# Unread TensorE products ahead of and between the first scores of a gated attention and experts block, and GpSimd's constants reordered

### What is the reference?

```python
# B = 16 batches, TOK = 128 rows, D = 512; all float32
x = x + tanh(g_xattn) * xattn(layernorm(x), ctx, ctx)
x = x + tanh(g_ffn) * ffn(layernorm(x), ...)

def xattn(q, k, v):                       # 8 heads of 16 rows; the 512 columns are the positions
    qh, kh, vh = (t.reshape(b * 8, 16, 512) for t in (q, k, v))
    sm = softmax(einsum('bdm,bdn->bmn', qh, kh) / sqrt(16))
    return einsum('bmn,bcn->bcm', sm, vh).reshape(b, 128, 512)

def ffn(y):                               # 2048 rows, 16 experts of width 256, 4 per row, and a shared one of width 1408
    combine = top 4 of softmax(y @ w_router), renormalised
    moe = sum over e of combine[:, e] * ((silu(y @ w_gate[e]) * (y @ w_up[e])) @ w_down[e])
    shared = (silu(y @ w_sh_gate) * (y @ w_sh_up)) @ w_sh_down
    return moe + sigmoid(y @ w_sh_expert_gate) * shared
```

### What was edited?

GpSimd makes one extra power, of the constant 1e-5, ahead of the first batch's deviation, in the tile that this deviation then overwrites. It makes the second batch's deviation before it clears the value tiles, and not after, and waits for it; s_const counts to 10 instead of 9. TensorE, after its wait for s_const, makes 28 products of the upper keys with themselves into a bank of PSUM that is overwritten later (16, then 6 and 6 more behind two waits), two more after every unit of scores of group 0 and after the first two of group 1, four after the first turned maxima and values, and three after each of the next two units. Nobody reads any of them.

```diff
--- before.py
+++ after.py
@@ -527,16 +527,19 @@
             fix_rows(pool, 0)
             fix_rows(pool, 1)
             pool.wait_ge(s_const, 4)
+            pool.tensor_tensor(rstd[0][:, :], eps[:, :], expo[:, :], ALU.pow).then_inc(s_const, 1)
+            pool.wait_ge(s_const, 5)
             deviation(0, 0)
             pool.affine_select(out=ident[:, :], in_=ident[:, :], compare_op=ALU.not_equal, fill=1.0,
                                base=0, pattern=[[-1, P]], channel_multiplier=1).then_inc(s_const, 1)
+            deviation(1, 1)
+            pool.wait_ge(rstd_done, 2)
             for j in range(2):
 
                 pool.memset(v_t[j][:, :, :, :], 0.0).then_inc(s_const, 1)
-            pool.wait_ge(s_const, 7)
+            pool.wait_ge(s_const, 8)
             for j in range(2):
                 pool.memset(v_t[j][:, :, :, HD:HD + 1], 1.0).then_inc(s_const, 1)
-            deviation(1, 1)
             pool.wait_ge(xn_done, 2)
             fix_rows(pool, 2)
             fix_rows(pool, 3)
@@ -704,7 +707,7 @@
                 if has_late(s):
                     copy_yn(batch_late(s), bank_of_turned(s))
 
-            act.wait_ge(s_const, 9)
+            act.wait_ge(s_const, 10)
             values_and_maxima(0, 0, None, LAST % 3)
             slots(act, slot)
             copy_out(NG - 1)
@@ -834,7 +837,7 @@
 
         @block.tensor
         def _(pe):
-            pe.wait_ge(s_const, 9)
+            pe.wait_ge(s_const, 10)
 
             def scores(i, g, r, u, n_th):
 
@@ -998,16 +1001,31 @@
                         if has_late(s):
                             normed_t(batch_late(s), bank_of_turned(s), yn_done, batch_late(s) + 1)
 
+            def unread(times):
+
+                for _ in range(times):
+                    pe.matmul(sb_ps[:, 0, :], k_hi[0][:, 0:P], k_hi[0][:, :], start=True, stop=True)
+
+            pe.wait_ge(k_hi_done, 1)
+            unread(16)
+            pe.wait_ge(xn_done, 2)
+            unread(6)
+            pe.wait_ge(q_lo_done, 2)
+            unread(6)
             for u in range(8):
                 for half in range(2):
                     scores(0, 0, 0, u, half)
+                unread(2)
             for u in range(2):
                 for half in range(2):
                     scores(1, 1, 0, u, half)
+                unread(2)
             values_and_maxima(0, 0, 0, LAST % 3)
+            unread(4)
             for u in range(2, 4):
                 for half in range(2):
                     scores(1, 1, 0, u, half)
+                unread(3)
             pe.wait_ge(o_cleared, 1)
             slots(pe, slot)
             by_values(3, NG - 1, KC - 1)
```

### What does the profiler show before the change?

The page is one execution under the profiler, slowest core; times in us unless marked ns, Lnnn a source line. Parts: engine busy times, 40 slices in busy tenths (PEclk is TensorE's granted clock), DMA queues, the critical chain, the costliest instruction groups (busy, mean ns, idle before and its releaser), DMA issues.

```text
span 1123.4 us, 21490 instructions
## 1 busy us (share of the span) xinstructions
PE 1094.6 (97%) x5718; PEld 738.5 (66%) x5719; DVE 811.1 (72%) x1164; ACT 529.0 (47%) x1055; POOL 569.3 (51%) x624
## 2 busy tenths in 40 slices
PE   2999999999999999999999999999999999999998
PEld 1344444444444448887888878888888888878887
DVE  5799999999999329753443566666666666649887
ACT  1588888888888731111111144444444444421110
POOL 3235544554453313057668257665845756148762
PEclk9999999999999999999999999999999999999999
DMA  8667777777776029934564166667675676433665
GB/s 225 170 182 211 219 222 207 202 236 202 212 202 187 30 77 405 375 139 165 200 222 169 66 197 216 195 182 228 183 223 180 188 222 180 139 105 104 181 195 185
DMA packets 138864, 214.34 MB, mean 191 GB/s; under 512 B 16192, under 2 KB 61760, under 8 KB 138816
## 3 DMA queue, kind: packets, MB, share of 16 engines
q1 hardware_dynamic: 108062, 131.11, 39.5%
q0 software_dynamic: 18016, 61.88, 17.6%
q10 hardware_dynamic: 12738, 20.76, 5.5%
HBM read 117.48 MB, written 91.75 MB: 186 GB/s over the span
## 4 chain that ended last, share of the span: by engine, by line
PE 63%; DVE 0%; ACT 0%; issue 0%
PE score_ps L144 21%; PE score_ps L1763 19%; PE d_ps L1789 10%; PE d_ps L1720 8%; PE o_ps L1720 3%; PE d_ps L1777 1%; PE o_ps L1777 1%; PE o_ps L1672 0%; PE o_ps L1675 0%; DVE y_all L1526 0%; PE score_ps L1684 0%; DVE th L1618 0%; PE o_ps L1692 0%; DVE hid L1623 0%; PE o_ps L1691 0%; ACT th L1379 0%
## 5 line engine op out<-in xcount | busy, mean ns | idle before, releaser
L742 DVE TENSOR_REDUCE maxima<-score_ps 128x2 f32<-128x1024 f32 x256 | 302.4, 1216 | 25.9 <-PE score_ps L856 25.7
L689 ACT ACTIVATE probs<-sb_ps 128x512 f32<-128x512 f32 x512 | 270.3, 595 | 54.8 <-PE sb_ps L883 54.5
L144 PE MATMUL score_ps<-yn_t,w_split 128*128 128x512 f32 x1056 | 254.7, 398 | 0.0
L1763 PE MATMUL score_ps<-w_split,x_split 128*128 x948 | 246.9, 398 | 0.0
L144 PEld LDWEIGHTS score_ps<-yn_t,w_split 128*128 128x128 f32 x1056 | 197.1, 188 | 51.8 <-issue 5.6
L1763 PEld LDWEIGHTS score_ps<-w_split,x_split 128*128 128x128 f32 x948 | 172.2, 188 | 32.5
L856 PE MATMUL score_ps<-places,q_stack 48*128 48x512 f32 x512 | 167.4, 482 | 22.4 <-DMA q_stack<-q_dram 17.3
L883 PE MATMUL sb_ps<-q_stack,places 50*128 50x512 f32 x512 | 172.8, 444 | 0.8 <-ACT probs L689 0.7
L1221 POOL CAST w_split<-w_raw 128x1024 fp32r<-128x1024 f32 x63 | 66.9, 1062 | 180.5 <-POOLq L1321 107.3
L1226 POOL TENSOR_TENSOR w_split<-w_raw,w_split 128x1024 fp32r<-128x1024 f32 x63 | 153.3, 2433 | 4.1
L894 PE MATMUL o_ps<-probs,v_t 128*17 128x512 f32 x1024 | 137.4, 609 | 0.0
(11 more groups left out here) (158 smaller groups left out, 1181.8 us busy)
## 6 DMA issues: line engine op xcount, KB each, us to landing
xs_dram<-zero SPq DMA_DIRECT2D x1, 20224.0 KB, 58.7
res_dram<-stage ACTq DMA_DIRECT2D x79, 256.0 KB, 2.5
places<-k_dram SPq DMA_DIRECT2D x64, 192.0 KB, 3.5
q_stack<-q_dram SPq DMA_DIRECT2D x64, 192.0 KB, 4.0
stage<-xs_dram SPq DMA_DIRECT2D x160, 64.0 KB, 2.3
h_split<-xs_dram SPq DMA_DIRECT2D x156, 64.0 KB, 2.3
w_raw<-in_L_ffn_w_gate_dram POOLq DMA_DIRECT2D x16, 512.0 KB, 4.4
w_raw<-in_L_ffn_w_up_dram POOLq DMA_DIRECT2D x16, 512.0 KB, 6.8
```

Source lines behind the costliest of these rows:

```text
L144: mm = pe.matmul(dst[i], w[:, k, f * P:(f + 1) * P], self.yn_t[:, b, k, t * self.SPAN:(t + 1) * self.SPAN], start=(k == 0 and n == 0), sto ...
L689: act.activation(probs_of(s.q, c)[:, head(j)[2], :], sb_ps[:, bank_of_score(s, e), :], ACT.Exp, scale=SCALE).then_inc(exp_done, 1)
L742: dve.tensor_reduce(maxima[q % 2][:, :].rearrange("p (h u) -> p u h", u=8)[:, u, :], sa_ps[:, pair_of_unit(q, g, u), :, :], AX_X, ALU.max) ...
L1763: mm = pe.matmul(gu_ps[j], x_split[j][:, b, k, :], w_split[:, bass.ds(at + (a * 3 * ex.PIECE + k * 2 * FE), 2 * FE)], start=(n == 0), stop ...
```

### How fast was the old version?

| | before |
|---|---|
| time, median of 3 | 1123.96 us (1123.54 to 1124.72) |
| profiled execution, its own time | 1125.15 us |
| its span | 1123.4 us |
| granted TensorE clock, whole span | 1.00 |
| TensorE busy | 1094.6 us (97%) |
| VectorE busy | 811.1 us (72%) |
| ScalarE busy | 529.0 us (47%) |
| GpSimd busy | 569.3 us (51%) |
| clearing v_t (GpSimd), at 6.20 us | 0.98 us |
| its columns of ones, at 7.24 us | 0.32 us |
| next rows landed, VectorE idle before | 38.89 us, 1.20 us |

### What was predicted before the run?

VectorE's seventeen maxima were taken to set the pace first, then TensorE at half pace. A gain of 4.0 us less 0.5 to 1 for the later first score left about 3.2 us: 1120.8 us, range 1118.3 to 1125.2.

### What happened to the run time?

Run time stayed within half a per cent, up by 0.41%.

The changed kernel takes 1128.67 us in the median (1128.21 to 1128.96, six runs) and the kernel before 1123.77 us (1123.28 to 1124.72, six runs): 4.9 us slower, ratio 1.0041, 95% interval 1.0031 to 1.0052. The forecast was 1120.8 us and faster. The profiled execution after took 1128.85 us (span 1127.0), the one before 1125.15 us (span 1123.4), which was 1.4 us above its median. The two traces can therefore account for 3.6 us of the 4.9, and the starts in the trace before can be somewhat later than is usual for that kernel.

A forecast was written before the change was run, and what follows sets the result against it.

The forecast's parts named there:

- TensorE is at half pace until about 50 us.: Products with the values take 1.91 us at 37.77 us and 1.05 us at 52.88 us, so TensorE was taken as slow until then.
- Made dense early, the stretch from the first products with the values to the turned outputs loses 4.0 us.: From 37.77 to 54.52 us, full pace was to cut the steps from 16.75 to 12.72 us.
- 28 products take 8.5 us, and the scores start 2 us late.: Ahead of the first score: start at 11 us, ten products slow, scores at 19.5 us instead of 17.32.
- Of that some 1.2 us comes back, because VectorE waited for the next rows anyway.: At 38.89 us VectorE already waited for the next rows, so some 1.2 us of the late start was to return.
- Products between the scores, two per maximum, fit.: Between the scores: two unread products per maximum of 1.15 us were claimed to fit.
- The other side: Sparse first exponentials return TensorE to half pace, nothing won, about 1125.5 us; chances: within 0.2% 0.25, slower 0.12.

### Why was the prediction wrong?

**The main cause.** The unread products stand in TensorE's program ahead of scores that VectorE is waiting for, and almost nothing comes back for the delay: the first products with the values start 3.91 us later, and the steps from there to the turned outputs, which were to shorten by 4.0 us, shorten by 0.33. Taking the products away group by group gave these ratios to the kernel before: 1.0041 with all of them, 1.0021 without the ten behind the first turned maxima, 1.0019 with the 28 leading products alone, 0.9997 with none and only GpSimd's part. So the ten cost about 2.2 us, the twenty between the scores nothing that shows, the 28 about 2.5, and GpSimd's reordering gave 0.3. The split is rough, as each ratio is known to about 0.0012 (1.3 us) and not all were measured on one chip. By the medians the ten cost 2.6 us (1128.67 against 1126.10 us, different chips) and the 28 3.4 us (1126.61 against 1123.25 us, same chip). In the traces the turned outputs are 2.83 us earlier without the ten and 2.96 us earlier without the 28; about half a microsecond of each is a chance difference in GpSimd's first power, told below.

**"TensorE is at half pace until about 50 us."** Right. Two rows of the kernel before show the same kind of instruction, one score product of 512 columns, on either side:

```profile
46.62 0.79 PE L856 MATMUL score_ps<-places,q_stack 48*128 48x512 f32 x1
...
59.15 0.49 PE L856 MATMUL score_ps<-places,q_stack 48*128 48x512 f32 x1
```

The granted clock in its windows reads 1.00 from the start all the same. The Trainium skill, "TensorE: Matmul & The Clock Gate", What's actually happening, says that the slow clock is the default and activity releases it. The traces agree in part, with pairs of 0.79 to 0.80 us from the first score on and levels of 0.50 and 1.00 once a change is recorded; but with only the 28 leading products left out TensorE worked from 16.21 to about 39 us without a gap and stayed at half pace.

**"Made dense early, the stretch from the first products with the values to the turned outputs loses 4.0 us."** This is the step that failed. It lost 0.33 us (16.42 us instead of 16.75). The leading products did raise the pace, at about 16 us, and the products between the scores held it. But then the first group's turned scores began, the unread products had ended, and the granted clock fell to 0.50 between 39 and 40 us, where it stayed until 53 us. The pace had been bought for the stretch from 20 to 39 us, in which VectorE's maxima set the time: 1.15 us each on average before, 1.17 after. With the 28 leading products alone the clock fell still earlier, at 23 us. The sum took full pace as something that lasts once it is there. Whether the 4.0 us could be had at all isn't shown: no run held the clock at 1.00 through the whole stretch. Where it was at 1.00 for more of it, the stretch was shorter: 14.91 us with the 28 leading products alone, and 14.10 us with the first group's turned scores made two and three times, but there the extra work before the stretch took back 0.79 us.

**"28 products take 8.5 us, and the scores start 2 us late."** The products took 8.55 us, as forecast. They began at 11.64 and not 11 us, so the first score came 2.80 us late against the kernel before. The fairer measure is the start that was to be had: with GpSimd's part alone the first score ran at 15.59 us (16.21 us in the trace with only the 28 left out), and with the 28 products alone at 20.23 us. The forecast set the late start against the old kernel and let the leading products eat an advantage that the same change had brought.

**"Of that some 1.2 us comes back, because VectorE waited for the next rows anyway."** VectorE's wait did shrink, from 1.20 to 0.19 us, but nothing of that reached the kernel. TensorE set what followed: its first products with the values started 3.91 us later, and VectorE's next wait for scores grew from 1.44 to 2.45 us. The rows' load had been delayed too, as SyncE issues it behind the first turned maxima: it moved from 34.07 to 36.15 us, and the rows were used at 41.79 us instead of 38.89.

**"Products between the scores, two per maximum, fit."** True of those (a unit of scores and two products takes 1.09 us), at full pace only: at half pace the same unit took 1.87 us, and the two kernels that lost or never had the pace there, one with the leading products started early and one without them, took 1133.43 and 1134.99 us. But the sum left out the ten products behind the first turned maxima. Four of them stood ahead of the next scores and left VectorE idle for 1.14 us at 32.07 us. The units with three more took 1.32 to 1.33 us, longer than a maximum, and all ten were in front of the first turned score.

**The other side.** The way to a slower kernel was named: TensorE falls back in the sparse stretch, the late start stays. That is what happened. Its time, 1125.5 us, was 3.2 us too low, since it held the ten products at nothing and counted the 1.2 us as returned. It had been given too small a chance.

### What carries over to other kernels?

Work added to raise TensorE's clock pays only if the clock is still up where TensorE sets the time, so look first at which stretch is bound by it, and whether the work in between keeps the clock up. Added instructions stand in program order: place them only where the engine waits anyway, and check each place, those between stages too, against the wait of the engine that paces. Measure the start that a change frees before spending it.

### What did the runs show that was not expected?

- TensorE worked without a gap and its pace didn't rise. With the 28 leading products left out it had no idle time from 16.21 us on, alternating two 48-row score products and two 128-row products, and ran at 0.79 us a pair until about 39 us. Just before the rise it made transposes, four 128-row products in a row, a pair of scores and three more 128-row products.
- The pace was also lost after short gaps: with the 28 leading products alone the granted clock fell at 23 us, after score products of 0.73 and 0.50 us with 1.09 us idle between them and 0.63 us idle behind; with the leading products started early it fell at 17 us, after 2.26 us of idle time.
- A recorded granted clock of 1.00 ahead of the first recorded change says nothing: the kernel before, which has no unread products, ran its score pairs in 0.80 us at a recorded 1.00. Durations of one kind of instruction tell the pace.
- GpSimd's first power takes 0.55 us when it starts just ahead of VectorE's subtraction (4.77 and 4.84 us with GpSimd's part alone), and 1.09 us when it starts just behind it (4.89 and 4.88 us in the changed kernel). It was ahead in two of the eight traces (0.55 us in both) and behind in six (1.05 to 1.10 us). Whoever is first by some hundredths of a microsecond decides whether the first scores' inputs come half a microsecond later. The Trainium skill, "GPSIMD Engine Reference", Specifications, says that GpSimd shares its SBUF interfaces with VectorE and contends with instructions that have two SBUF inputs; the subtraction has two, and the traces agree. The extra power placed ahead of it (0.58 us) didn't shorten it in the changed kernel, where it took 1.09 us against 1.06 before.
- GpSimd's reordering helped in another way than by the power: VectorE's normalising of the first rows took 1.45 us at 6.01 us in the kernel before, beside GpSimd's clearing of v_t, and 0.55 us at 6.03 us in the changed kernel, where the clearing comes later. The kernel's time shows little of it (ratio 0.9997, interval 0.9985 to 1.0010).
